# The transposed embeddings of a recommendation tower stored feature by feature instead of sample by sample

## The chip, the cores and the metric

One NeuronCore of a Trainium2 chip runs the whole program; the other cores are idle. The metric is device time in microseconds from launch to end, as the median of several executions of the same kernel.

## The reference, cut to what matters

A batch of 2048 samples looks up 32 tables of 128 wide rows. Of each sample's 32 embeddings all pairwise dot products are formed, 496 of them, 16 dense features are appended, and a three-layer perceptron turns the 512 numbers into one.

```
e = jnp.stack([tbl_0[ids[:, 0]], ..., tbl_31[ids[:, 31]]], axis=1)   # (2048, 32, 128)
dot = jnp.einsum('bnd,bmd->bnm', e, e)
z = dot[:, iu, ju]                                                    # upper triangle, 496
h = jnp.concatenate([z, dense_ctx], axis=1)
h = jnp.maximum(h @ W_top1 + b_top1, 0.0)                             # 512 -> 512
h = jnp.maximum(h @ W_top2 + b_top2, 0.0)                             # 512 -> 256
y = h @ W_top3                                                        # 256 -> 1
```

## The kernel before, in words

The batch is cut into 16 tiles of 128 samples, and two tiles make a block (BS = 256 samples), so there are 8 blocks. Everything is float32. Twenty-two of the 32 features are gathered by GpSimd (POOL), one indirect DMA for each feature and tile (L252), into `gathered`, sample on the partition. The other ten, whose tables are small, are looked up on TensorE: VectorE (DVE) makes one-hot rows (L307), and TensorE multiplies the table, split in a high and a low part, by them (L581), which gives 128 x 256 values of a feature, embedding dimension on the partition, in the PSUM tile `looked`.

The dot products need the embedding dimension on the partition. Gathered features are turned by TensorE, four at a time, into the PSUM tile `trans` (L593). ScalarE (ACT) then copies every `trans` (L458, 4 features x 128 samples) and every `looked` (L465, 2 features x 256 samples) into one SBUF tile, `embT`. For each sample, `dot` (L606) takes the sample's 32 columns of `embT` both as the weights and as the moving operand of one matmul and writes 32 x 32 dot products. Four samples lie beside each other in the four 32-column strips of the array (`s` in 0 to 3). A float32 matmul is two instructions in the trace, so a tile's 128 samples are 256 matmul rows and 256 weight loads.

DVE and ACT move the results out of PSUM into `pairs` (L198), two of the four strips each, in 10 copies a strip and tile. The layers (L616, L625, L636) of the block before run on TensorE between the turns of the current block, with ACT applying bias and ReLU (L483).

The order on each engine is written out by hand, in the loop over blocks. On TensorE (`main_part`): lookups 2 to 9 with the turns of tile 0 between them, layer 1 of the block before with the remaining turns of tile 0 and two turns of tile 1, `dot(k, 0)`, turn, layer 2, turn, layer 2, lookup 0 of the next block, turn, layer 3, turn, lookup 1 of the next block, `dot(k, 1)`. On ACT: after `dot(k, 1)` the copy of the first `looked` of the next block, then the 20 copies into `pairs`, then the copies into `embT` that the lookups and turns ask for; after `dot(k, 0)` the 20 copies, then `move_turned`, ReLU, `move_turned`, ReLU, `move_turned`. `trans` and `looked` have two buffers each, so a turn or a lookup waits until ACT has emptied the buffer used two before (`trans_free`, `looked_free`). `dot` waits for the copies into `embT` and for both engines' copies out of `dots`. POOL issues its gathers a block ahead: it waits for the turn that frees a buffer (L248) and for the row numbers that DVE copies after `dot(k, 1)` (L315).

Of the kernel before, what the change touches and what calls it, by code (L numbers as in the profile page):

```python
# [31 lines left out]
P = 128  # L32
BATCH = 2048
FEATS = 32
# [4 lines left out]
BS = BLOCK_TILES * P  # L39
# [13 lines left out]
NG = len(GATHERED)  # L53
# [15 lines left out]
QT = P // QUADS  # L69
# [23 lines left out]
def group(g):  # L93

    return range(g * GROUP, min((g + 1) * GROUP, NG))
# [12 lines left out]
def build(nc, ids, lookup_ids, lookup_counts, row_counts, first_rows, tables, dense, eye, w1, b1, w2, b2, w3, out):  # L108
    with ExitStack() as ctx:
        def sb(name, shape, dt=F32):  # L110
            return ctx.enter_context(nc.sbuf_tensor(name, shape, dt))
# [18 lines left out]
        onehot = sb("onehot", [P, SLOT_AT[RING], BS], F32R)  # L130
        high = sb("high", [P, CHUNK_AT[NL] * P], F32R)
        low = sb("low", [P, CHUNK_AT[NL] * P], F32R)
        embT = sb("embT", [P, BS, FEATS])
        pairs = sb("pairs", [P, PLANES, BS])

        lookup_sb = pairs[0:BLOCKS * NL, 0, :].bitcast(I32)
# [289 lines left out]
        def _(act):  # L426
# [27 lines left out]
            def move_turned(k, h, g):  # L454

                act.wait_ge(turned, 2 * GROUPS * k + (GROUPS * h + g + 1))
                places = group(g)
                nc.scalar.copy(  # L458
                    embT[:, h * P:(h + 1) * P, places[0]:places[-1] + 1].rearrange("p b f -> p f b"),
                    trans[g % 2][:, 0:len(places), :]).then_inc(trans_free, 1)  # L460

            def move_looked(k, j):

                act.wait_ge(lookups, NL * k + (j + 1))
                nc.scalar.copy(embT[:, :, NG + j - 1:NG + j + 1].rearrange("p b f -> p f b"),  # L465
                               looked[j // 2 % 2][:]).then_inc(looked_free, 1)

            def lookups_and_turns(k, with_highs=False):
                for j in range(NL):
                    if with_highs and j + RING + 1 < NL:  # L470
                        round_high(j + RING + 1)

                    if j % 2 == 1 and (with_highs or j > 1):
                        move_looked(k, j)
                    for g in turns_after_lookup(j):
                        move_turned(k, 0, g)
# [37 lines left out]
            def layers_and_turns(k):  # L514

                for c in range(C1):
                    relu(k - 1, c)
                    for h, g in turns_after_chunk(c):
                        move_turned(k, h, g)
                wait_dots(k, 0)  # L520
                move_quad(k, 0, 2)
                move_quad(k, 0, 3)
                move_turned(k, 1, SECOND_TURNS)
                relu(k - 1, C1)
                move_turned(k, 1, SECOND_TURNS + 1)
                relu(k - 1, C1 + 1)
                move_turned(k, 1, SECOND_TURNS + 2)

            def second_dots(k):

                wait_dots(k, 1)
                move_looked(k + 1, 1)
                move_quad(k, 1, 2)
                move_quad(k, 1, 3)
# [33 lines left out]
        def _(pe):  # L568
# [27 lines left out]
            def dot(k, h, halves=False):  # L596

                pe.wait_ge(looked_free, LOOKED_BANKS * k + (LOOKED_BANKS + 2))
                pe.wait_ge(trans_free, 2 * GROUPS * k + (GROUPS * (h + 1) + 2))

                pe.wait_ge(pairs_dve, 2 * k + (h + 1))
                pe.wait_ge(pairs_act, 2 * k + (h + 1))
                for t in range(QT):
                    for s in range(QUADS):
                        e = embT[:, h * P + s * QT + t, :]
                        inst = nc.tensor.matmul(dots[32 * s:32 * s + 32, t, :], e, e, start=True, stop=True)  # L606
                    if halves and t == QT // 2 - 1:
                        inst.then_inc(half_dotted, 1)
                inst.then_inc(dotted, 1)
# [42 lines left out]
            for g in range(FIRST_TURNS, GROUPS):  # L652
                turn(0, 0, g)
            dot(0, 0)
            for g in range(GROUPS):
                if g == GROUPS - 1:
# [3 lines left out]

            look_up(1, 1)
            dot(0, 1)
            pe.wait_ge(weights_loaded, 5 * DMA)

            def main_part(k):


                for j in range(1, NL):
                    if j > 1:
                        look_up(k, j)  # L670
                    for g in turns_after_lookup(j):
                        turn(k, 0, g)
                wait_pairs(2 * k, k)

                for c in range(C1):
                    layer1(k - 1, c)
                    for h, g in turns_after_chunk(c):
                        turn(k, h, g)
                dot(k, 0)
                turn(k, 1, SECOND_TURNS)  # L680
                layer2(k - 1, 0)
                turn(k, 1, SECOND_TURNS + 1)
                layer2(k - 1, 1)
# [100 lines left out]
```

## Time and profile before

| | |
|---|---|
| device time, median of 3 runs | 515.24 us (514.03 to 517.47) |
| span of the profiled execution, first to last instruction | 508.8 us |
| device time of the profiled execution itself | not given apart from its span; the median is 6.4 us above the span |
| TensorE matmul busy | 402.7 us (79%), 6328 instructions |
| VectorE busy | 314.8 us (62%) |
| ScalarE busy | 300.0 us (59%) |
| GpSimd busy | 347.7 us (68%) |
| mean granted TensorE clock | 0.906 of 2.4 GHz |

The shares are means over a span with several stages. The chain of waits says which engine's work ended last at each point, and the rows further down show single stages of it. A group's mean time is that of one instruction. Matmuls overlap, so their busy time is no measure of their pace; how many begin in a stretch is.

### The profile page before, as it was taken

Reading aid. Unit: us, or ns where it says so; the run is one execution under the profiler, and the core shown is the slowest. Engines: PE = TensorE matmul, PEld = TensorE weight load, DVE = VectorE, ACT = ScalarE, POOL = GpSimd, SP = SyncE. Lnnn points to the kernel's source line nnn. Section 1 sums busy time; section 2 is a strip of 40 time slices with the busy share of each in tenths; the row PEclk is TensorE's granted clock in tenths of the full one; section 3 lists DMA queues with packets and bytes.
Section 4 is the critical chain, followed back from the end, with each engine's and each line's share of the span. In section 5 each row is a group of like instructions: output and inputs, shape, how many; then the busy total and the mean of one; then the engine's idle time right before and its main releaser. Section 6 shows DMA issues by size and latency. Waiting matters only on the chain.

```text
span 508.8 us, 15692 instructions
## 1 busy us (share of the span) xinstructions
PE 402.7 (79%) x6328; PEld 369.5 (73%) x6328; DVE 314.8 (62%) x1056; ACT 300.0 (59%) x541; POOL 347.7 (68%) x356
## 2 busy tenths in 40 slices
PE   0297368897799969898779969898679969797547
PEld 0297268786689859797779858797679859796547
DVE  5596757857296466955486475955486484913380
ACT  3254566657295484746484484756485493846782
POOL 4777777777777777777777777777777777771000
PEclk9999969899789978899598988899798988899878
DMA  7766311221113111131113111131113111110000
GB/s 202 192 188 207 123 53 55 74 83 56 54 53 98 53 55 53 46 103 53 52 52 103 52 53 52 52 103 53 52 52 103 52 53 52 54 53 20 1 2 2
DMA packets 15822, 36.46 MB, mean 72 GB/s; under 512 B 7162, under 2 KB 7450, under 8 KB 15668
## 3 DMA queue, kind: packets, MB, share of 16 engines
q0 software_dynamic: 11264, 23.09, 15.9%
q1 hardware_dynamic: 3764, 12.20, 7.6%
q10 hardware_dynamic: 768, 0.80, 0.6%
q8 instruction: 19, 0.31, 0.3%
q14 instruction: 7, 0.06, 0.0%
HBM read 36.01 MB, written 0.05 MB: 71 GB/s over the span
## 4 chain that ended last, share of the span: by engine, by line
PE 51%; ACT 28%; issue 10%; DVE 7%; DMA 3%; SPq 1%; ACTq 0%; DVEq 0%
ACT pairs L198 21%; PE looked L581 18%; PE hidden L616 13%; PE dots L606 11%; DVE onehot L307 5%; PE trans L593 4%; ACT embT L458 4%; PE hidden L636 2%; DMA w_place<-tbl 2%; ACT embT L465 1%; DMA row_sb<-lookup_rows 1%; DVE low L302 1%; DVE pairs L198 1%; PE hidden L625 1%; ACT h2T L483 1%
## 5 line engine op out<-in xcount | busy, mean ns | idle before, releaser
L252 POOL DMA_INDIRECT gathered<-tbl,rows x352 | 347.5, 987 | 112.3 <-issue 103.6
L581 PE MATMUL looked<-onehot,high 125*128 125x256 f32 x656 | 184.1, 314 | 26.9 <-DVE onehot L307 24.4
L198 DVE COPY pairs<-dots 32x160 f32<-32x160 f32 (+7 forms) x340 | 138.5, 407 | 70.4 <-PE dots L606 64.5
L581 PE MATMUL looked<-onehot,low 125*128 125x256 f32 x656 | 177.5, 304 | 0.0
L307 DVE TENSOR_SCALAR onehot<-row_sb 125x256 fp32r<-125x256 f16 x656 | 149.4, 301 | 26.9 <-PE looked L581 25.6
L581 PEld LDWEIGHTS looked<-onehot,high 125*128 125x128 f32 x656 | 140.9, 215 | 30.2 <-issue 28.6
L198 ACT COPY pairs<-dots 32x160 f32<-32x160 f32 (+7 forms) x340 | 139.5, 410 | 34.4 <-PE dots L606 29.1
L581 PEld LDWEIGHTS looked<-onehot,low 125*128 125x128 f32 x656 | 140.7, 214 | 0.2
L593 PE MATMUL trans<-eye_sb,gathered 128*128 128x128 f32 x352 | 61.9, 301 | 54.5 <-ACT embT L458 52.8
L458 ACT COPY embT<-trans 128x512 f32<-128x512 f32 x96 | 95.7, 1003 | 12.9 <-PE trans L593 12.6
L465 ACT COPY embT<-looked 128x512 f32<-128x512 f32 x40 | 44.1, 1102 | 95.5 <-PE dots L606 48.2
L593 PEld LDWEIGHTS trans<-eye_sb,gathered 128*128 128x128 f32 x352 | 45.3, 155 | 62.8 <-ACT embT L458 38.1
L616 PE MATMUL hidden<-pairs,w_place 128*128 128x256 f32 (+1 forms) x360 | 77.7, 368 | 0.0
L616 PEld LDWEIGHTS hidden<-pairs,w_place 128*128 128x128 f32 x360 | 63.4, 202 | 5.9
L606 PE MATMUL dots<-embT 128*32 128x32 f32 x4096 | 55.7, 202 | 14.5 <-issue 10.8
L606 PEld LDWEIGHTS dots<-embT 128*32 128x32 f32 x4096 | 46.3, 111 | 24.8 <-issue 22.5
L483 ACT ACTIVATE h1T<-hidden,b_sb 128x256 f32<-128x256 f32 (+1 forms) x36 | 16.1, 450 | 37.8 <-PE hidden L616 37.8
L625 PE MATMUL hidden<-h1T,w_sb 128*128 128x256 f32 (+1 forms) x144 | 32.5, 375 | 5.4 <-ACT h1T L483 5.4
L328 DVE TENSOR_SCALAR row_sb<-row_sb,first_rows_sb 128x2304 f16<-128x2304 f16 (+1 forms) x16 | 8.4, 569 | 37.3 <-DMA row_sb<-lookup_rows 37.3
L625 PEld LDWEIGHTS hidden<-h1T,w_sb 128*128 128x128 f32 x144 | 25.5, 206 | 8.1 <-ACT h1T L483 5.6
L440 ACT CAST high<-w_place 125x1024 fp32r<-125x1024 f32 (+1 forms) x10 | 10.7, 1070 | 17.8 <-DMA w_place<-tbl 17.8
L636 PEld LDWEIGHTS hidden<-w_sb,h2T 128*128 128x128 f32 x48 | 10.7, 327 | 4.5 <-ACT h2T L483 4.5
(21 smaller groups left out, 45.9 us busy)
## 6 DMA issues: line engine op xcount, KB each, us to landing
gathered<-tbl,rows POOLq DMA_INDIRECT x352, 2.5
row_sb<-lookup_rows SPq DMA_DIRECT2D x7, 640.0 KB
w_place<-tbl SPq DMA_DIRECT2D x9, 448.0 KB
w_place<-w SPq DMA_DIRECT2D x1, 1280.0 KB
row_sb<-lookup_rows ACTq DMA_DIRECT2D x1, 640.0 KB
w_place<-tbl SPq DMA_DIRECT2D x1, 560.0 KB
w_sb<-w SPq DMA_DIRECT2D x1, 512.0 KB
w_place<-tbl SPq DMA_DIRECT2D x9, 52.0 KB
```

Source lines behind the costliest of these rows:

```text
L198: inst = copy(pairs[32 * c:32 * c + n, 0:cols, first + t0:first + t1].rearrange("p r t -> p t r"), dots[32 * s:32 * s + n, t0:t1, m:m + cols])
L252: nc.gpsimd.indirect_dma_start(out=gathered[:, h, g, :], out_offset=None, in_=tables[f], in_offset=bass.IndirectOffsetOnAxis(ap=rows[h][:, ...
L307: inst = nc.vector.tensor_scalar(onehot[0:RP, SLOT_AT[j % RING] + c, :], row_sb[0:RP, j, :], float(c), None, ALU.is_equal)
L458: nc.scalar.copy(embT[:, h * P:(h + 1) * P, places[0]:places[-1] + 1].rearrange("p b f -> p f b"), trans[g % 2][:, 0:len(places), :]).then ...
L465: nc.scalar.copy(embT[:, :, NG + j - 1:NG + j + 1].rearrange("p b f -> p f b"), looked[j // 2 % 2][:]).then_inc(looked_free, 1)
L483: nc.scalar.activation(dst[:, c, cols], hidden[u % 2][:, cols], ACT.Relu, bias=bias[:, c:c + 1]).then_inc(relu_done, 1)
L581: inst = nc.tensor.matmul(looked[bank][:, half, :], part[0:RP, at:at + P], onehot[0:RP, SLOT_AT[j % RING] + c, :], start=(c == 0 and part ...
L593: inst = nc.tensor.transpose(trans[g % 2][:, j, :], gathered[:, h, place, :], eye_sb[:])
L606: inst = nc.tensor.matmul(dots[32 * s:32 * s + 32, t, :], e, e, start=True, stop=True)
L616: inst = nc.tensor.matmul(hidden[c % 2][:, cols], w1_sb[:, r, c * P:(c + 1) * P], pairs[:, r, cols], start=(r == 0), stop=(r == PLANES - 1))
L625: inst = nc.tensor.matmul(hidden[c % 2][:, cols], w2_sb[:, r, c * P:(c + 1) * P], h1T[:, r, cols], start=(r == 0), stop=(r == C1 - 1))
L636: inst = nc.tensor.matmul(y[:, h:h + 1], h2T[:, r, h * P:(h + 1) * P], w3_sb[:, r:r + 1], start=(r == 0), stop=(r == C2 - 1))
```

## The change

The tile `embT` is laid out as [partition, feature, sample] instead of [partition, sample, feature]. The two ACT copies that fill it now write runs of 128 or 256 samples, where before each float32 value went 128 bytes behind the last. The operand of the dots, the 32 features of one sample, was a run of 128 bytes; now it is 32 float32 values that lie BS x 4 = 1024 bytes apart. Number, shape and order of all instructions stay as they are, and so do all waits.

```diff
-        embT = sb("embT", [P, BS, FEATS])
+        embT = sb("embT", [P, FEATS, BS])
...
                 nc.scalar.copy(
-                    embT[:, h * P:(h + 1) * P, places[0]:places[-1] + 1].rearrange("p b f -> p f b"),
+                    embT[:, places[0]:places[-1] + 1, h * P:(h + 1) * P],
                     trans[g % 2][:, 0:len(places), :]).then_inc(trans_free, 1)
...
                 act.wait_ge(lookups, NL * k + (j + 1))
-                nc.scalar.copy(embT[:, :, NG + j - 1:NG + j + 1].rearrange("p b f -> p f b"),
+                nc.scalar.copy(embT[:, NG + j - 1:NG + j + 1, :],
                                looked[j // 2 % 2][:]).then_inc(looked_free, 1)
...
                 for t in range(QT):
                     for s in range(QUADS):
-                        e = embT[:, h * P + s * QT + t, :]
+                        e = embT[:, :, h * P + s * QT + t]
                         inst = nc.tensor.matmul(dots[32 * s:32 * s + 32, t, :], e, e, start=True, stop=True)
```

## Rows read from the trace of the kernel before

**Rows 1.** The page, part 4: the chain that ended last, by line.

```profile
PE 51%; ACT 28%; issue 10%; DVE 7%; DMA 3%; SPq 1%; ACTq 0%; DVEq 0%
ACT pairs L198 21%; PE looked L581 18%; PE hidden L616 13%; PE dots L606 11%; DVE onehot L307 5%; PE trans L593 4%; ACT embT L458 4%; PE hidden L636 2%; DMA w_place<-tbl 2%; ACT embT L465 1%; DMA row_sb<-lookup_rows 1%; DVE low L302 1%; DVE pairs L198 1%; PE hidden L625 1%; ACT h2T L483 1%
```

**Rows 2.** The chain in order of time, behind a second dot: start us, us, what.

```profile
197.60 0.15 ACT embT L465
...
207.47 1.02 ACT embT L458
208.49 0.89 ACT embT L465
...
209.50 5.32 PE looked L581 x32
...
215.25 4.31 PE looked L581 x36
```

**Rows 3.** The same view, behind a first dot, up to the second.

```profile
243.03 1.04 ACT embT L458
...
244.33 0.94 ACT embT L458
...
245.59 1.87 PE hidden L636 x8
```

**Rows 4.** Waits: who waited for whom, us in total, times, longest.

```profile
POOL gathered L252 <- issue: 103.6, 340, 0.3
...
PE trans L593 <- ACT embT L458: 52.8, 16, 9.0
...
PEld dots L606 <- issue: 22.5, 67, 2.4
...
POOL gathered L252 <- PE trans L593: 2.7, 9, 0.3
```

**Rows 5.** Groups by form: shapes, count, busy us, mean ns, idle before.

```profile
L458 ACT COPY embT<-trans 128x512 f32<-128x512 f32 x80 | 86.2, 1082 | 1.1 <-PE trans L593 0.8
...
L616 PE MATMUL hidden<-pairs,w_place 128*128 128x256 f32 x280 | 65.1, 379 | 0.0
...
L606 PE MATMUL dots<-embT 128*32 128x32 f32 x4096 | 55.7, 202 | 14.5 <-issue 10.8
...
L465 ACT COPY embT<-looked 128x512 f32<-128x512 f32 x40 | 44.1, 1102 | 95.5 <-PE dots L606 48.2 <-PE looked L581 47.3
L198 ACT COPY pairs<-dots 32x160 f32<-32x160 f32 x90 | 40.8, 453 | 29.3 <-PE dots L606 28.3
...
L440 ACT CAST high<-w_place 125x1024 fp32r<-125x1024 f32 x9 | 9.4, 1048 | 14.5 <-DMA w_place<-tbl 14.5
...
L198 ACT COPY pairs<-dots 32x64 f32<-32x64 f32 x30 | 8.0, 265 | 0.3
```

**Rows 6.** The chain in order of time, in block 0: start us, us, what.

```profile
49.62 1.03 ACT embT L465
...
66.46 1.03 ACT embT L458
...
68.75 1.04 ACT embT L458
```

**Rows 7.** L606 alone, all 16 dots' stretches summed: us, PE busy, PEld busy.

```profile
sum 65.39, PE 52.62 PEld 44.97; mean PE 3.29 PEld 2.81
```

**Rows 8.** Instructions in order of time, TensorE, at the start of a dot.

```profile
460.71 0.98 PE L606 MATMUL dots<-embT 128*32 128x32 f32 x92
```

**Rows 9.** L606 alone in stretches: us, PE busy (count), PEld busy (count), clock, DMA.

```profile
251.33:253.30 1.97, 1.97 (x137) 1.97 (x137) 0.51 0.22 62
253.30:255.05 1.75, 1.59 (x137) 1.33 (x126) 1.00 0.14 42
```

**Rows 10.** Chain in order of time, layer 1 in a block: start us, us, what.

```profile
219.56 2.16 PE hidden L616 x10
```

**Rows 11.** Instructions in order of time: a group's last gather, and its turns.

```profile
451.83 0.95 POOL L252 DMA_INDIRECT gathered<-tbl,rows  x1 [0.30 <-issue]
...
467.69 0.60 PE L593 MATMUL trans<-eye_sb,gathered 128*128 128x128 f32 x4
```

**Rows 12.** The page, part 6: the gathers, us from issue to landing.

```profile
gathered<-tbl,rows POOLq DMA_INDIRECT x352, 2.5
```

## The prediction

> **What bounds the kernel now.** I read the chain of waits first. TensorE and ACT hand the end to each other: 51% of the chain is TensorE's, 28% ACT's [rows 1]. Of the lines that the change touches the dots hold 11%, the copies into `embT` 4% and 1%. So this edit trades two things that both lie on the path: ACT's copies, which should get shorter, and the dots, whose operands get scattered.
>
> Then I read the chain in order of time, to see which of the 120 copies count. In a steady block (about 58 us) ACT is on it twice. Behind a second dot ACT copies one `looked`, does its 20 copies out of `dots`, then one `trans` and one more `looked`, and only then do TensorE's lookups go on [rows 2]. Behind a first dot it is two copies of `trans`, ahead of layer 3 [rows 3]. All the other copies of a block fall under lookups and layer 1, where TensorE runs without a pause. The wait view says the same: 52.8 us of TensorE's idle time at the turns ends with a copy into `embT`, in 16 waits [rows 4]. Most of each such wait is the 20 copies queued ahead on ACT, which do not change.
>
> **The copies, step by step.** A copy of 512 values costs 1082 ns from `trans` and 1102 from `looked` [rows 5]. What would it cost in runs? ACT's rounding of a table writes runs: 1024 values in 1048 ns. The fixed part comes from the copies out of `dots`: 453 ns for 160 values and 265 for 64 gives 1.96 ns a value and 140 ns fixed. Half of the 908 ns that are left of 1048, plus 140, is 594 ns. A copy of 512 thus saves 0.49 to 0.51 us. I take 0.49, since copies behind each other overlap a little (0.89 us on the chain against 1.10).
> - Behind each second dot: three copies, 3 x 0.49 = 1.5 us.
> - Behind each first dot: two copies, 1.0 us. Next comes layer 3, which waits for the ReLU right behind them, so the gain reaches it.
> - Seven blocks have both: 7 x 2.5 = 17.5 us. Block 0 has three copies on the chain, with fewer overlaps [rows 6]: 1.5 us. Together 19 us, off which I take half a microsecond for copies that overlap: 18.5 us.
> - The copies that are hidden give nothing. If a dot were to end later, they would be hidden all the more.
>
> The clock could add to this. Behind a second dot, 32 lookup matmuls take 5.32 us, and 36 shortly after take 4.31, that is 3.83 for 32 [rows 2]: part of the 32 ran at the 1.2 GHz level, behind TensorE's idle time. If the shorter idle time kept the 2.4 GHz level, 1.5 us a block came back, 10 us in all. The idle time behind the 20 copies mostly stays, so I count nothing, and keep 10 us for the low end.
>
> **The dots, step by step.** The 16 dots take 65.4 us, 4.09 us each for 256 matmuls [rows 7], so 16 ns a matmul. But that is not TensorE's own pace. At the start of a dot 92 begin within 0.98 us less the last one's 0.2 [rows 5, 8]: 8.5 ns each. The rest is time in which the weight loads wait for nothing but the next instruction, 22.5 us in 67 waits [rows 4]. The half clock is the proof: with the clock at 0.51, 137 matmuls began in 1.97 us, 14.4 ns each, and at full clock the other 119 in 1.75 us, 14.7 ns each [rows 9]. Half the speed costs nothing here, because the next instructions are not there sooner. So there is a cover of about 8 ns a matmul, and a scattered read costs only what goes beyond some 16 ns.
>
> How long is a scattered read? No row shows TensorE reading one. In runs, a 256-column matmul takes 216 ns [rows 10], 0.84 ns a column of float32, so 32 columns take 27 ns; matmuls that start every 8.5 ns thus overlap about threefold, across the four strips. The nearest price of a value that is not in a run is ACT's write: 1.96 ns a value in the copies into `pairs`, whose inner step is 1 KB too, and 1.84 in those into `embT`, (1082 - 140) / 512 [rows 5]. I use 1.84, the row of more values. Then 32 values take 59 ns for the moving operand and 59 for the weights.
> - Lower bound: a scattered read costs TensorE nothing, 0 us. With 59 ns and the threefold overlap, loads beside matmuls, it is 20 ns, 5.0 us a dot, 0.9 more than now.
> - Upper bound: 59 ns with the weight load beside and no overlap of the strips, 15.1 us a dot, 11.0 more. Weights and data one behind the other with no overlap would be 118 ns, 30.2 us a dot.
> - My value: weights and data read one behind the other, since both now come from the same scattered cells, and the four strips overlapping in full: 118 / 4 = 29.5 ns. That is 7.55 us a dot, 3.46 more, 16 x 3.46 = +55 us. I take it because it keeps the overlap that the rows show and gives up only the cover.
>
> The Trainium skill has a rule against this change (SBUF — State Buffer, "Door 1: The DMA port swizzle"): SBUF is read in lines of 16 bytes, an engine needs at least two hits in a line to hide the memory's latency, and each step to a new line costs extra. The copies' rows bear it out for writes; for TensorE's reads no row does. A read of one value a line at half the pace would be 17 ns a matmul by it, an estimate, which the cover hides; the sum would then be a gain of about 14 us.
>
> **Who waits for the longer dots.** Both dots are on the path in every block, with ACT's and DVE's 20 copies each waiting for the last matmul, and turns, layers and lookups queued behind it on TensorE. Nothing hides them. POOL's row numbers for the next second tile also come behind `dot(k, 1)`, on DVE, but a longer block gives POOL more room than it takes.
>
> **The sum.** Span 508.8 - 18.5 + 55 = 545.3 us. The median is 6.4 us above the profiled span, which gives 551.7, so 552 us.
>
> **The rivals.**
> - *The dots stay under the instruction supply* (up to 17 ns a matmul). For it: the half-clock stretch, and 59 / 4 = 15 ns if weights and data are read side by side and all four strips overlap. Against it: twice the scattered reads at once, from one small region. The Trainium skill (TensorEngine Tiling (Array Packing), "Key Properties") says that different tiles can do their weight loads and matmuls in parallel, which the start every 8.5 ns agrees with; by that rule the time is this rival's. The gain isn't 18.5 us then but less, because POOL becomes the bound: it issues without a real wait, 340 times with only its 0.3 us of issue between gathers, and 2.7 us in all for buffers [rows 4]. The last full group's last gather starts at 451.83 and lands 2.5 us later, at 454.3 [rows 11, 12]; its turns are at 467.69, so the schedule can move up by 13.4 us there, and two copies behind it give 1.0: about 14.4 us, **501 us**.
> - *The dots cost what the copies give*: 19 to 22 ns a matmul, 0.8 to 1.5 us a dot, 13 to 24 us against 18.5: **510 to 521 us**. For it: the threefold overlap of today's rows.
> - *No overlap of strips*: the four strips share one reader, 59 ns a matmul, and this is the point where the overlap of today is lost. 16 x 11.0 = +176 us, **673 us**. For it: the rows show only runs being read that fast, and a scattered operand touches 32 places where today there is one run. With 118 ns it would be 16 x 26.1 = +418 us, 915 us.
> - *The copies don't get shorter*, because reading PSUM is what costs 1.84 ns a value, not writing. Against it: both copies read PSUM in order, and only the written side jumps. It would add 18 us to any case.
>
> **How the numbers follow.** Up to 17 ns: 0.32, at 498 to 507 us. 17 to 22 ns: 0.14, mostly within 1% (which is about what a measurement of this kernel can tell from no change). 22 to 45 ns, my forecast: 0.33, at 520 to 617 us. Beyond: 0.21. Cases of both signs hold most of the chance; the forecast's own range is 520 to 617. The range that should hold the time 8 times in 10 goes from 498, the POOL bound with a little of the clock's gain, to 670, about where no overlap would end. Faster by over 1%: 0.33; within 1%: 0.12; slower: 0.55.
>
> **What the profile after would show.** Copies of 512 values into `embT` near 0.6 us: the first step. The stretch of a dot near 7.5 us, and its matmul and weight load rows longer than 202 ns and what they were: the second. Gaps of instruction supply gone from the dots if the reads are slow, still there if they are free. In the rival with POOL, turns wait for gathers, a wait that no row of before has at the turns of a steady block. What would make this wrong above all is the price of a scattered read on TensorE: each 1 ns a matmul beyond 16 is 4.1 us of the whole.

## The result and the profile after

The changed kernel takes 567.89 us (median of 4 runs, 565.85 to 569.79) against 515.75 us for the kernel before on the same chip: 1.1027 times as long, with a 95% interval of 1.0977 to 1.1077. It is 52 us slower. The ratios here and below are of the faster runs of both kernels, since some executions of one kernel take over 1% more than others, and times measured on different chips are compared by their ratios to the kernel before. The span of the profiled execution is 567.4 us against 508.8; that difference is larger than 52 us because the profiled execution of before was shorter than its median, which the forecast's 6.4 us made up for.

First, the groups by form (shapes, count, busy us, mean ns, idle before). Before, the gathers and the one-hots in the first two lines had means of 987 and 301 ns and the dots' weight loads 111 ns; the other lines answer to [rows 5]:

```profile
L252 POOL DMA_INDIRECT gathered<-tbl,rows x352 | 414.3, 1177 | 112.5 <-issue 105.1 <-DVE rows L282 5.5 <-PE trans L593 1.8
L307 DVE TENSOR_SCALAR onehot<-row_sb 125x256 fp32r<-125x256 f16 x656 | 193.2, 428 | 26.3 <-PE looked L581 25.0
...
L606 PE MATMUL dots<-embT 128*32 128x32 f32 x4096 | 121.7, 319 | 1.1 <-ACT embT L465 0.8 <-issue 0.3
L606 PEld LDWEIGHTS dots<-embT 128*32 128x32 f32 x4096 | 119.4, 229 | 4.1 <-issue 2.4 <-ACT embT L465 1.0
L458 ACT COPY embT<-trans 128x512 f32<-128x512 f32 x80 | 75.0, 939 | 12.2 <-PE trans L593 11.8
...
L465 ACT COPY embT<-looked 128x512 f32<-128x512 f32 x40 | 23.7, 593 | 149.0 <-PE looked L581 77.5 <-PE dots L606 71.5
```

The copies from `looked` fell from 1102 to 593 ns, one nanosecond from what the fixed part and the price of a run gave (594). The copies from `trans` have a mean of 939, and the gathers and the one-hots, which the change does not touch, got slower too. A mean that moves where nothing was edited asks for the single instructions.

The dots alone, as in [rows 6, 7] (us, PE busy, PEld busy, clock, DMA); the first line is one steady dot, the second the sum over all 16:

```profile
511.37:518.73 7.36, 7.36 (x255) 7.36 (x256) 1.00 0.19 47
...
sum 117.82, PE 117.51 PEld 117.39; mean PE 7.34 PEld 7.34
```

All 16 dots take 117.8 us where they took 65.4, and TensorE is busy without a gap in each; the waits for instructions are gone (22.5 us before [rows 4], 2.4 now, in the row of the weight loads above). Each matmul takes 28.8 ns, 7.36 us / 256.

Now what lies beside the dots: instructions in order of time, ACT and POOL beside a first dot (316.7 to 324.0), then POOL and DVE beside a second (340.5 to 347.8). The last two lines are POOL and DVE in the kernel before, beside its second dot (308.6 to 312.3):

```profile
316.78 4.60 ACT L458 COPY embT<-trans 128x512 f32<-128x512 f32 x1
...
316.69 1.03 POOL L252 DMA_INDIRECT gathered<-tbl,rows  x1 [0.30 <-issue]
318.03 1.56 POOL L252 DMA_INDIRECT gathered<-tbl,rows  x1 [0.30 <-issue]
...
340.99 8.53 POOL L252 DMA_INDIRECT gathered<-tbl,rows  x1 [0.30 <-issue]
...
340.61 8.06 DVE L307 TENSOR_SCALAR onehot<-row_sb 125x256 fp32r<-125x256 f16 x8 [3.14 <-PE looked L581]
...
308.79 1.00 POOL L252 DMA_INDIRECT gathered<-tbl,rows  x1 [0.30 <-issue]
...
308.68 1.82 DVE L307 TENSOR_SCALAR onehot<-row_sb 125x256 fp32r<-125x256 f16 x8 [3.13 <-PE looked L581]
```

A copy of 512 values that takes 0.6 us elsewhere takes 4.6 us while TensorE reads the scattered operands. Eight one-hots take 8.1 us (1.8 before), and one gather, which overlaps them, takes 8.5 us. So the changed dots do more than last longer: beside them the other engines are held up, which is called starving below. Where they are held up (a port or the memory itself) the trace doesn't show. The page's chain has changed to match, against [rows 1]:

```profile
POOL 40%; PE 24%; issue 14%; DVE 10%; ACT 8%; DMA 2%; POOLq 0%; DVEq 0%; ACTq 0%
```

That chain suggests that POOL is the new bound. The experiments say otherwise.

### The profile page after: what moved, and what is told of

Same layout as the page of the kernel before. It is cut to its first block, busy times and chain, and to the rows that moved or that the text cites. A ratio compares the mean times of both kernels' runs of the same rounds, so it can differ in the third digit from the quotient of the medians.

```text
span 567.4 us, 15692 instructions
## 1 busy us (share of the span) xinstructions
PE 467.6 (82%) x6328; PEld 438.4 (77%) x6328; DVE 359.4 (63%) x1056; ACT 274.3 (48%) x541; POOL 414.5 (73%) x356
## 4 chain that ended last, share of the span: by engine, by line
POOL 40%; PE 24%; issue 14%; DVE 10%; ACT 8%; DMA 2%; POOLq 0%; DVEq 0%; ACTq 0%
POOL gathered L252 40%; PE dots L606 7%; ACT pairs L198 7%; PE hidden L616 6%; DVE onehot L307 6%; PE looked L581 6%; DVE pairs L198 4%; PE trans L593 2%; DMA gathered<-tbl,rows 1%; PE hidden L625 1%; PE hidden L636 1%; ACT embT L458 1%; DMA ids_sb<-ids 1%; ACT h2T L483 0%; PE looked L636 0%
## 5 line engine op out<-in xcount | busy, mean ns | idle before, releaser
L252 POOL DMA_INDIRECT gathered<-tbl,rows x352 | 414.3, 1177 | 112.5 <-issue 105.1
L307 DVE TENSOR_SCALAR onehot<-row_sb 125x256 fp32r<-125x256 f16 x656 | 193.2, 428 | 26.3 <-PE looked L581 25.0
L581 PE MATMUL looked<-onehot,low 125*128 125x256 f32 x656 | 175.1, 301 | 0.0
L581 PEld LDWEIGHTS looked<-onehot,high 125*128 125x128 f32 x656 | 138.3, 211 | 40.9 <-issue 25.5
L606 PEld LDWEIGHTS dots<-embT 128*32 128x32 f32 x4096 | 119.4, 229 | 4.1 <-issue 2.4
L606 PE MATMUL dots<-embT 128*32 128x32 f32 x4096 | 121.7, 319 | 1.1 <-ACT embT L465 0.8
L465 ACT COPY embT<-looked 128x512 f32<-128x512 f32 x40 | 23.7, 593 | 149.0 <-PE looked L581 77.5
L458 ACT COPY embT<-trans 128x512 f32<-128x512 f32 x96 | 80.8, 844 | 25.7 <-PE trans L593 25.3
L483 ACT ACTIVATE h1T<-hidden,b_sb 128x256 f32<-128x256 f32 (+1 forms) x36 | 19.3, 538 | 51.8 <-PE hidden L616 51.7
L328 DVE TENSOR_SCALAR row_sb<-row_sb,first_rows_sb 128x2304 f16<-128x2304 f16 (+1 forms) x16 | 9.8, 654 | 16.9 <-DMA row_sb<-lookup_rows 16.9
L315 DVE COPY rows<-rows_all 128x32 int32 (+1 forms) x14 | 3.5, 249 | 24.6 <-DMA gathered<-tbl,rows 24.6
```

The costliest lines, as they stand in the source:

```text
L252: nc.gpsimd.indirect_dma_start(out=gathered[:, h, g, :], out_offset=None, in_=tables[f], in_offset=bass.IndirectOffsetOnAxis(ap=rows[h][:, ...
L307: inst = nc.vector.tensor_scalar(onehot[0:RP, SLOT_AT[j % RING] + c, :], row_sb[0:RP, j, :], float(c), None, ALU.is_equal)
L458: nc.scalar.copy(embT[:, places[0]:places[-1] + 1, h * P:(h + 1) * P], trans[g % 2][:, 0:len(places), :]).then_inc(trans_free, 1)
L465: nc.scalar.copy(embT[:, NG + j - 1:NG + j + 1, :], looked[j // 2 % 2][:]).then_inc(looked_free, 1)
L483: nc.scalar.activation(dst[:, c, cols], hidden[u % 2][:, cols], ACT.Relu, bias=bias[:, c:c + 1]).then_inc(relu_done, 1)
L581: inst = nc.tensor.matmul(looked[bank][:, half, :], part[0:RP, at:at + P], onehot[0:RP, SLOT_AT[j % RING] + c, :], start=(c == 0 and part ...
```

## The experiments

### Is it the reads of the dots?

```diff
-                        e = embT[:, :, h * P + s * QT + t]
-                        inst = nc.tensor.matmul(dots[...], e, e, start=True, stop=True)
+                        f, q = divmod(s * QT + t, 4)
+                        run = embT[:, f, h * P + 32 * q:h * P + 32 * q + 32]
+                        inst = nc.tensor.matmul(dots[...], run, run, start=True, stop=True)
```

> The feature-major tile stays, so the copies stay cheap, but each dot reads a run of 32 samples of one feature in place of the 32 features of one sample, so the dot products are of the wrong numbers; all counts and waits are the same. If the scattered reads are the whole loss, the dots fall back to about 4.1 us each, a copy from trans has a mean near 600 ns again (939 in the changed kernel), and the gathers a mean near 987 ns (1177 there). The time then is what the copies give, capped by POOL: about 501 us, 0.97 of before. If something else in the layout costs (the copies' writes, the gathers), it stays above 515 us.

Measured: 509.27 us (10 runs), 0.9907 of before (0.9866 to 0.9948). The dots' stretches sum to 65.6 us again, the copies from `trans` have a mean of 593 ns and the gathers of 991. So all the harm is in the scattered reads, and layout and writes are sound. But it gained 4.8 us (0.0093 x 514.2), not the 14 expected. The chain in order of time shows why, behind a second dot (as [rows 2]):

```profile
260.66 1.95 DVE onehot L307 x8
262.61 1.61 DVE onehot L307 x7
264.25 0.43 DVE pairs L198
...
268.83 0.76 DVE onehot L307 x4
269.64 0.81 DVE onehot L307 x3
270.50 0.53 PE looked L581
```

ACT is no longer last there. DVE, which copies its own two strips and makes one-hots between them, is next, and the lookup waits for it. The wait view has this too: TensorE's turns wait for ACT's copies 44.6 us in total where it was 52.8, but its lookups wait for one-hots 11 times and 37.0 us, where it was 4 times and 24.4 us. The copies were cheaper by what was predicted, and DVE stood close behind. The trace of the kernel before showed this already, in the stretch behind a second dot (us, then busy us of PE, PEld, DVE, ACT and POOL, clock, DMA):

```profile
255.84:267.60 11.76, 9.36 (x77) 8.76 (x75) 11.40 (x36) 11.41 (x24) 9.02 (x10) 0.97 0.18 52
```

DVE's 11.40 us and ACT's 11.41 us are level. No run took work from DVE alone, so how much of the missing gain is DVE's rests on these views.

### Weights, data, or both?

```diff
-                        inst = nc.tensor.matmul(dots[...], run, run, start=True, stop=True)
+                        inst = nc.tensor.matmul(dots[...], e, run, start=True, stop=True)     # weights_scattered
+                        inst = nc.tensor.matmul(dots[...], run, e, start=True, stop=True)     # data_scattered
```

> Only the weights of each dot are read with the step of 1 KB, the moving operand is a run (the dot products are of the wrong numbers). My theory: weights and data share one path, 59 + 59 ns over four strips; the weights alone then cost 15 ns a matmul, under the instruction supply, and a dot takes about 4.1 to 4.5 us, the kernel about 505 us. Rival: weights and data are read side by side and only two strips overlap; then weights alone still cost 29 ns a matmul, a dot takes 7.4 us, and the kernel is near 568 us.

> Only the moving operand of each dot is read with the step of 1 KB, the weights are a run (the dot products are of the wrong numbers). My theory: 59 ns over four strips, 15 ns a matmul, a dot of 4.1 to 4.5 us, about 505 us. Rival, read side by side with two strips overlapping: 29 ns a matmul, 7.4 us a dot, near 568 us. If the two halves differ, one of the operands carries the cost alone.

One steady dot of each, weights first (same columns as above):

```profile
291.99:296.78 4.79, 4.79 (x256) 4.79 (x256) 1.00 0.22 55
```
```profile
290.81:295.52 4.71, 4.71 (x255) 4.71 (x256) 1.00 0.24 56
```

18.7 and 18.4 ns a matmul: neither the 15 of my theory nor the 29 of the rival. With the 8.5 ns at which matmuls on runs start [rows 8], the steps are even: none scattered 8.5, one 18.6, both 28.8. Each scattered operand adds 10.1 ns, whichever it is. So the times of weights and data add up, as I had assumed: 14.4 ns for a scattered operand and 4.2 for a run (half of 28.8 and of 8.5) make 18.6. What I had missed is that the run operand takes its own part of the time beside the scattered one. Whether the two operands wait for each other on a shared path or only at the place in memory where their values lie was not separated: in the changed kernel both are the same values. The kernels took 520.7 and 519.7 us (one run each), not the 505 expected. The gathers (990, 987), copies and one-hots are not slower than before in either, though the dots already run without gaps: at this row length starving needs both operands scattered.

### Does POOL set the end?

Two kernels ask this. One moves DVE's one-hots out of the second dot:

```diff
-                next_onehot(k + 1, RING)
                 move_results(k - 1)
-                next_onehot(k + 1, RING + 1)
...
                 wait_dots(k, 1)
                 next_rows(k, 1)
+                next_onehot(k + 1, RING)
+                next_onehot(k + 1, RING + 1)
```

> The changed kernel with VectorE's two one-hot groups that run beside the second dot of a block moved behind it (16 instructions a block), all else the same. Theory: the gathers that take 6 to 8.6 us (eight of them) do so because VectorE, slowed by the scattered reads, holds what GpSimd needs to write its descriptors; with VectorE idle in the dot they take 1.0 to 1.6 us as beside the first dots, the gathers' mean falls from 1177 to about 1030 ns, POOL no longer sets the end, and the time falls from 568 to about 555 us. Rival: the scattered reads stop the gathers themselves; then the long gathers stay and the time does not fall, or rises by the 3 us a block that the one-hots now come late.

Measured: 581.97 us, 1.1322 of before (1.1206 to 1.1438), slower than the changed kernel and far from the 555 us of the theory. The gathers did what the theory said: the mean is 1024 ns, and two of 352 exceed 2 us where eight did, both in the first dot of block 0, where DVE still has work beside it. Under three of the seven second dots that had gathers beside them POOL now issues none, as it waits for turns; the 17 gathers under the other four take at most 1.4 us. So it is DVE's starved one-hots that hold the gathers up, beside TensorE's reads. But the time rose by about 15 us (1.1322 - 1.1027 of before), since the one-hots now come late, and new waits took the place of the long gathers. The wait view (us in total, times, longest) has both:

```profile
DVE rows L315 <- PE dots L604: 81.8, 7, 14.0
...
PE looked L579 <- DVE onehot L307: 59.0, 18, 20.5
...
POOL gathered L252 <- PE trans L591: 48.9, 10, 12.1
```

This kernel moves two things at once, so it doesn't settle whether POOL was the bound. The other one takes work from POOL alone:

```diff
-                        for g in group(q):
+                        for g in group(q)[:1] if q == GROUPS - 1 else group(q):
                             f = GATHERED[g]
```

> The changed kernel with one gather less for each tile, 42 in place of 44 a block (feature 22 of the gathered ones is left out and its neighbour is turned twice, so its dot products are wrong). GpSimd has 2.6 us less work a block. If GpSimd, held up by the starved second dots, sets the block of 64.9 us, the block falls to what TensorE needs, near 64 us, and the time to 560 to 563 us. If the chain's 40% of POOL is a tie that costs nothing, the time stays within 1% of 568 us. Either way the long gathers beside the second dots stay.

Measured: 565.21 us, ratio 1.1027 (1.0922 to 1.1132), the ratio of the changed kernel itself. With 16 gathers less the long ones are still there (mean 1186 ns), and the page's chain has lost POOL:

```profile
PE 42%; DVE 24%; ACT 14%; issue 9%; POOL 5%; DMA 3%; SPq 0%; DVEq 0%; ACTq 0%; POOLq 0%
```

The interval of the ratio, 5 us to either side, is too wide to settle it. The traces do: POOL's 40% was a tie, or near one. With POOL's work made less, TensorE, DVE and ACT take a block in the same time (first dots begin 65.2 us apart in both kernels' middle blocks), and the chain picks one of those that end together. Of the two outcomes expected, the 5 to 8 us for POOL as the bound did not come.

### What makes a scattered read dear?

The next kernels keep the feature-major tile and let a dot read 32 values of one feature, every fourth (`run = embT[:, f, h * P + q:(h + 1) * P:4]`) or every second (`run = embT[:, f, at:at + 63:2]`), or keep the right operands and lengthen each feature's row (`[P, FEATS, BS + 4]`, `+ 1`, `+ 32`), or read with a step of 128 bytes from the tile of the kernel before (`embT[:, h * P + 32 * q:h * P + 32 * q + 32, f]`).

> Feature-major tile; each dot reads, as weights and as data, 32 values of one feature that lie 16 bytes apart in place of 1 KB (the dot products are of the wrong numbers). One scattered operand added 10.1 ns to the 8.5 ns of a matmul that reads runs, two added 20.3. If it is leaving the 16 bytes that counts, a dot takes 7.4 us as with 1 KB, 28.8 ns a matmul. If the distance counts (1 KB steps that meet in one part of the memory), 16 bytes cost less, and a dot lies between 4.1 and 6 us.

> The same with a step of 8 bytes (the dot products are of the wrong numbers). If what counts is how many pieces of 16 bytes are touched, it is 32 pieces a matmul in place of 64: with 0.45 ns a piece 14.4 ns a matmul, under the instruction supply, and a dot takes about 4.1 us. If every value that is not next to the last costs alike, a dot takes 7.4 us.

> The changed kernel with 4 unused values behind each feature, so the 32 values of a sample lie 1040 bytes apart in place of 1024. At 16 bytes a matmul took 16.5 ns, at 1024 bytes 28.8. If the cost at 1024 is that all steps meet in one part of the memory, 16 bytes more spread them: a dot falls to about 4.2 us, no copy and no gather is starved, and the time falls to that of the kernel with a step of 16 bytes, about 514 us. If it is only that they are far apart, nothing changes: 7.4 us a dot, 568 us.

> As before with 32 unused values: a step of 1152 bytes, 1024 + 128. If the memory's parts follow each other every 16 bytes over less than 128 bytes, this step meets the same part each time as 1024 does: 7.4 us a dot. If they repeat only beyond 128 bytes, the dot lies below that. If only distance counts, 7.4 us, as for 1040.

> The kernel before (sample-major tile, dear copies) with each dot reading 32 samples of one feature, 128 bytes apart (the dot products are of the wrong numbers). It gives the dot's cost without the copies' gain. If 128 bytes meet in one part of the memory like 1024: 7.4 us a dot and 515 + 52 = 567 us, or somewhat more for starved copies; if the parts repeat only beyond 128 bytes, a dot between 4.2 and 7 us and 517 to 560 us.

> The changed kernel with 1 unused value behind each feature: a step of 1028 bytes. Each value still lies in another 16 bytes than the last, and every fourth step goes on to the next 16. If four steps in a row meet in one part and then move on, the cost lies between that of 1040 and 1024: 4.2 to 7.4 us a dot. If only distance counts, 7.4 us.

One steady dot of each (the same columns), with steps of 16 and 8 bytes, then rows of 1040 and 1152, the step of 128, and rows of 1028:

```profile
286.38:290.60 4.22, 4.22 (x255) 4.22 (x256) 1.00 0.17 47
```
```profile
285.33:288.77 3.44, 3.20 (x255) 2.77 (x256) 1.00 0.20 57
```
```profile
288.18:292.38 4.20, 4.20 (x255) 4.20 (x256) 1.00 0.18 47
```
```profile
311.55:318.95 7.40, 7.40 (x256) 7.40 (x256) 1.00 0.19 50
```
```profile
290.28:294.43 4.15, 4.15 (x255) 4.12 (x256) 1.00 0.18 48
```
```profile
292.19:296.51 4.32, 4.32 (x256) 4.32 (x256) 1.00 0.23 61
```

In the table, the kernel's times come from several chips, on which the kernel before has medians of 512.6 to 515.8 us and single runs of 506.8 to 517.5, so a time of one run is good to some 5 us.

| step of the values | steady dot, us | ns a matmul | kernel, us |
|---|---|---|---|
| run (4 bytes) | 3.3 to 3.9 | under the instruction supply | 509.3 |
| 8 bytes | 3.44 | under the instruction supply | 507.0 (one run) |
| 16 bytes | 4.22 | 16.5 | 514.1 (one run) |
| 128 bytes, tile of before | 4.15 | 16.2 | 518.8 (one run) |
| 1028 bytes | 4.32 | 16.9 | 517.9 (one run) |
| 1040 bytes | 4.20 | 16.4 | 513.90, ratio 1.0071 (1.0026 to 1.0115) |
| 1152 bytes | 7.40 | 28.9 | 561.1 (one run) |
| 1024 bytes (the change) | 7.36 | 28.8 | 567.89, ratio 1.1027 |

Two separate costs come apart. Up to 8 bytes a step costs nothing that shows. From 16 bytes on a matmul takes about 16.5 ns, and the dots run without a gap, so this is the price of the reads and no longer the instruction supply. It is a little above what the supply allows. All 16 dots of the kernel with rows of 1040 bytes:

```profile
sum 74.21, PE 68.43 PEld 67.87; mean PE 4.28 PEld 4.24
```

That is 8.6 us more than with run reads (65.6), and the kernel is 8.4 us above that one (1.0071 - 0.9907 of before). And at 1024 and 1152 bytes a matmul takes 28.8 ns, with the other engines starved. Four unused values a row (0.5 KB more in each partition) take 49 us off the changed kernel (1.1027 - 1.0071 of before), and its gathers and copies are back at 987 and 594 ns. But this only returns to the time of the kernel before, or just above it: the reads cost again what the cheap copies gave.

So distance is not what costs; 1028 and 1040 bytes are as far as 1024. That the step of 128 bytes is cheap and a row of 1152 dear looks like a contradiction, if only one operand's own steps count. The two differ in how the four strips lie: in the feature-major tile the strips' samples are 32 x 4 = 128 bytes apart, in the other test 32 bytes apart. If the memory's parts repeat every 128 bytes, then at 1024 and 1152 bytes all values of all four strips meet in one part, and at 128 bytes each strip meets in a part of its own. At 1028 and 1040 bytes the values of a strip move through the parts, and strips that start one after another stand in different ones. That fits the pace in all eight rows, but it was put together after them and not tried by itself: moving the strips' samples closer at a step of 1024 bytes would. Nor does it say why 1152 bytes, at the same pace, starves less: the copies from `trans` have a mean of 734 ns there against 939, and the longest gather beside a second dot takes 7.0 us against 8.6.

### A version that keeps both gains

The 8-byte result and the cheap writes suggest keeping the sample-major tile of the kernel before and turning only the order inside the copies, so that they walk the tile in memory order and step in PSUM instead:

```diff
-                    embT[:, h * P:(h + 1) * P, places[0]:places[-1] + 1].rearrange("p b f -> p f b"),
-                    trans[g % 2][:, 0:len(places), :]).then_inc(trans_free, 1)
+                    embT[:, h * P:(h + 1) * P, places[0]:places[-1] + 1],
+                    trans[g % 2][:, 0:len(places), :].rearrange("p f b -> p b f")).then_inc(trans_free, 1)
```

(and the same for `looked`).

> The kernel before with only the order inside its two copies changed: they walk the sample-major tile in the order of memory, so they write runs of 16 bytes (trans) or 8 bytes (looked), and read PSUM with a step of 512 or 1024 bytes. If it is the scattered write that cost 1.84 ns a value, a copy from trans falls from 1082 to about 600 to 700 ns and the time to that of the kernel with run reads, 0.99 of before. If reading PSUM with a step costs what the write did, copies and time stay within 1% of before; the copies from looked, with runs of 8 bytes, may gain less.

```profile
L458 ACT COPY embT<-trans 128x512 f32<-128x512 f32 x80 | 47.2, 591 | 2.1 <-PE trans L593 1.7
...
L465 ACT COPY embT<-looked 128x512 f32<-128x512 f32 x40 | 25.1, 628 | 119.5 <-PE looked L581 70.7 <-PE dots L606 48.8
```

Measured: 505.77 us, 0.9879 of before (0.9815 to 0.9943). The copies are nearly as cheap as in the feature-major tile, the dots' reads are untouched, and this is the lowest time of the study with the right results; its interval overlaps that of the kernel with run reads. Reading PSUM with a step of 512 bytes costs ACT nothing (591 ns against 593, with pieces of 16 bytes written). The copies from `looked`, which write pieces of 8 bytes and read with a step of 1024, take 35 ns more; which of the two costs it was not separated.

## Why the prediction was right, point by point

**The direction and the range** held: 552 us forecast, 498 to 670, against 567.9. The range was wide enough for cases of both signs, so it is the term for the dots that carries the direction.

**The price of a copy** was right: 594 ns forecast, 593 measured where no dot lies beside it.

**The gain from the copies** was the step that missed most. I wrote 18.5 us, and 14.4 with POOL as the cap; the kernel with run reads gained 4.8 us and the one with reordered copies 6.2 us (0.0121 of before). I followed the chain to ACT and asked what POOL would do, but not what DVE would: it had the one-hots of the same lookups to deliver, and stood close behind ACT. In the prediction's sum this term should have been 5, not 18.5.

**The dots** were sized right: 7.55 us each forecast, 7.36 measured, and +55 us against 117.8 - 65.4 = +52.4. There is a cover, but the half clock does not prove that it reaches 16 ns: in the stretch at 0.51, the 1.2 GHz level, TensorE was busy 1.97 of 1.97 us [rows 9], so 14.4 ns was its own pace there and it waited for no instruction. Steady dots on runs at full clock took 3.3 to 3.9 us, 12.9 to 15.2 ns a matmul, and at 16.4 ns the 16 dots already cost 8.6 us more than on runs. The mechanism was right in part. Weights and data do add up, and 118 / 4 came close to 28.8. But that closeness is partly luck: 1.84 ns was ACT's price for writes 128 bytes apart, and nothing tied it to TensorE's reads 1024 bytes apart. It is not the price of any scattered read: at 1040 bytes the same reads take 16.4 ns. The 28.8 ns belongs to this row length.

**What I didn't have** is the starving of the other engines. The changed kernel stands 0.112 of before's time (1.1027 - 0.9907) above the kernel with run reads, 57.7 us; the dots are longer by 117.8 - 65.6 = 52.2 us of that. The 5 us left go with the starved copies, one-hots and gathers, mostly under the longer dots themselves. That is a difference of two measured ratios, each good to 2 or 3 us. The kernel with rows of 1040 bytes, where nobody is starved, gives the same: it is 49 us below the changed kernel, of which the dots are 117.8 - 74.2 = 43.6. Which engine carries the 5 us was not separated; that it isn't POOL alone is what the kernel with fewer gathers shows.

**The sum** was thus 37 us, of which the gain was 14 too large and the starving's 5 and the dots' -3 were missing: 37 + 14 + 5 - 3 = 53, with 52 measured. The two large misses went the same way, towards slower, and did not cancel.

**The rivals.** The dots did not stay under the instruction supply, so the POOL bound of 501 us never came into play, nor would it have: DVE stood before it. That the copies would not get shorter is refuted. No overlap of strips (59 ns a matmul) is refuted.

**Small steps.** At a step of 8 bytes a dot takes no longer than on runs, at 16 bytes 16.5 ns a matmul. The Trainium skill's rule of two hits in a line of 16 bytes (SBUF — State Buffer, "Door 1: The DMA port swizzle") is borne out for TensorE's reads by these two: a step of 8 bytes has two values in a line, a step of 16 one. The estimate from it was 17 ns. At 1024 and 1152 bytes the 28.8 ns measured decide instead. The rule that tiles load weights and multiply in parallel (TensorEngine Tiling (Array Packing), "Key Properties") agrees with the starts every 8.5 ns on runs, but scattered at 1024 bytes weights and data add up, 10.1 ns each beyond that.

## What to carry to other kernels

A layout that gives one engine runs and another a step should be checked for the step's length as well: 1024 bytes cost 28.8 ns a matmul and slowed three other engines, 1040 bytes cost 16.4 and slowed none, for four unused values a row. Here that padding undid the loss and won nothing against the kernel before. Before trading layouts, try the loop order inside the copy: here it gave the cheap writes with no scattered read at all. And when a wait is shortened, look at every engine that delivers to the same consumer; the chain names only the last one, and a share of 40% can be a tie.

## What the runs showed of the hardware that I had not expected

- TensorE's reads can starve the others: beside dots that read both operands with a step of 1024 bytes, an ACT copy of 512 values took 4.6 us instead of 0.6 and eight one-hots took 8.1 us instead of 1.8. A gather's issue beside those one-hots took 8.5 us instead of 1.0; beside such dots without one-hots it took 0.9 to 1.6. With one operand scattered, none of this.
- One 16-byte offset in the row length (1024 to 1040) takes a matmul from 28.8 to 16.4 ns.
- A step of 8 bytes costs TensorE's reads nothing that shows; a step of 512 bytes in PSUM costs ACT's reads nothing that shows, and one of 1024 at most 35 ns a copy of 512 values.
